# Sigma's chain and the blocks' chain in the first two stages of a four-layer metaformer: a PSUM bank of its own, one power for the inverses, another order on GpSimd, and a later split

### What is the reference?

```
# stage 0, on LayerNorm(x), for each image of n = 256 tokens
x0, x1, x2 = xf@w1 + b1, xf@w2 + b2, xf@w3 + b3
sim = x0[:, :, None] * x1[:, None, :]
feats = einsum('bn,bnm->bm', x2, softmax(sim, axis=1))
x = x + sigmoid(feats) * xf
# stage 1, on tn = LayerNorm(t); processed: for the 127 of an image's 256 tokens with the
# highest router weight w, (gelu(tn@W1 + b1)@W2 + b2) * w; 0 for the others
t = t + processed(tn) + tn
```

```
def step(i, carry):
    a, b, c = carry
    d = normalize(einsum('oihw,o,i,h->w', K, a*, b*, c*))
    c = normalize(einsum('oihw,o,i,w->h', K, a*, b*, d*))
    b = normalize(einsum('oihw,o,h,w->i', K, a*, c*, d*))
    a = normalize(einsum('oihw,i,h,w->o', K, b*, c*, d*))
# normalize(v) = v / (norm(v) + 1e-12)
```

### What does the change do?

Five things change.

- *seg3.* The inverses of the four norms were built one after the other, each as a power of one column. Now products of the norms, each with its 1e-12, are formed first, and one power of three columns gives the three factors for va, Mm and vc (minus1 has three columns for it). The result is the same up to rounding. It is used by the steps of all four stages with sigma.
- *GpSimd's order.* In stages 0 and 1 rstd comes first: rstd, seg1, seg2 in u=0 and rstd, seg3, front in u=1. In stage 5, seg3 was already behind rstd.
- *The bank.* In stages 0 and 1 the slots use bank 7, in stages 2 and 5 bank 6 as before. TensorE's wait for the split ahead of a slot goes (in stage 0 it moves behind the slot, before gate_rows, which reads the split values), and so does the wait for ScalarE's copy before the turn.
- *gate_rows* is divided: the rows are made before slot 2, the columns (gate_cols), which give a_rows, behind it.
- *The split* of a block moves from the end of the block two before it into the block just before it, behind ebias in stage 0 and behind the row's diagonal (L1737) in stage 1 (split_behind). The split before the loops of stages 0 and 1 goes.

The diff, without the repeats (the bank as an argument of times, contract and the slots, and the same renaming in the other stages):

```diff
@@ sigma's third segment on GpSimd @@
-                inverse(0, nrm[:, 0:1], None)
-                inverse(1, nrm[:, 1:2], factor(0))
-                mul(factor(3), factor(0), factor(1))
-                mul(factor(4), factor(3), factor(0))
-                inverse(5, nrm[:, 2:3], factor(4))
-                mul(factor(6), factor(4), factor(5))
-                mul(factor(7), factor(4), factor(6))
-                inverse(8, nrm[:, 3:4], factor(7))
-                mul(factor(9), factor(7), factor(8))
-                mul(factor(10), factor(9), factor(6))
+                link(pool.tensor_scalar(scl[:, 3:4], nrm[:, 0:1], 1e-12, None, ALU.add))
+                link(pool.tensor_scalar(scl[:, 0:1], scl[:, 3:4], 1e-12, nrm[:, 1:2], ALU.mult, ALU.add))
+                mul(scl[:, 4:5], scl[:, 3:4], scl[:, 0:1])
+                link(pool.tensor_scalar(scl[:, 5:6], scl[:, 4:5], 1e-12, nrm[:, 2:3], ALU.mult, ALU.add))
+                mul(scl[:, 6:7], scl[:, 4:5], scl[:, 5:6])
+                link(pool.tensor_scalar(scl[:, 1:2], scl[:, 6:7], 1e-12, nrm[:, 3:4], ALU.mult, ALU.add))
+                mul(scl[:, 2:3], scl[:, 1:2], scl[:, 5:6])
+                link(pool.tensor_tensor(scl[:, 7:10], scl[:, 0:3], minus1[:], ALU.pow))
@@ GpSimd's order in a block @@
-                    if s not in MOE and first_half:
+                    if s == 2:
                         seg1(step)
-                    if s in (0, 1) and second_half:
-                        seg3(step)
                     if s in MOE and (u == 0 or not wrap):
                         powers(i * 2 + (MOE0[s] + u + 1), s)
                     if u == 0:
                         prep(i * 2 + 2 - wrap, s_next)
                     elif not wrap:
                         prep(i * 2 + 3, s)
-                    if s in MOE and first_half:
+                    if s != 2 and first_half:
                         seg1(step)
                     if first_half:
                         seg2(step)
-                    if s not in (0, 1) and second_half:
+                    if second_half:
                         seg3(step)
@@ ScalarE and TensorE: the slots take the bank; 7 in stages 0 and 1, 6 elsewhere @@
-                    (slot1 if u == 0 else slot3)(i + STEP0[s])
+                    (slot1 if u == 0 else slot3)(i + STEP0[s], bank[7])
@@ TensorE, stage 0 @@
-            def gate_rows(b, u):
+            def gate_rows(u):
 
                 for j in range(2):
                     exact(bank[2 * u + j][:, :], rep_hi[:, j, :], rep_lo[:, j, :], u)
+
+            def gate_cols(u):
+
                 for t in range(NT):
                     ins = pe.matmul(bank[4 + u][:, t:t + 1], tokens(u, t), gcol[:, 1:2], start=True, stop=True)
                 ins.then_inc(a_rows, 1)
...
-                    pe.wait_ge(vt_ready, b + 2)
-                    (slot1 if u == 0 else slot3)(i + STEP0[s])
+                    (slot1 if u == 0 else slot3)(i + STEP0[s], bank[7])
                     if u == 0 or not wrap:
+                        pe.wait_ge(vt_ready, b + 2)
                         pe.wait_ge(block_done, b + 2)
-                        gate_rows(b + 1, 1 - u)
+                        gate_rows(1 - u)
                     if u == 0:
-                        slot2(i + STEP0[s])
-                    pe.wait_ge(ch_act, i * 3 + (3 * STEP0[s] + 4 + u))
+                        slot2(i + STEP0[s], bank[7])
+                    if u == 0 or not wrap:
+                        gate_cols(1 - u)
                     prep_ahead(prep, i, u, s, s_next, wrap)
@@ TensorE, stage 1 @@
-                    pe.wait_ge(vt_ready, b + (NB * s + 2))
-                    (slot1 if u == 0 else slot3)(i + STEP0[s])
+                    (slot1 if u == 0 else slot3)(i + STEP0[s], bank[7])
...
-                        slot2(i + STEP0[s])
-                    pe.wait_ge(ch_act, i * 3 + (3 * STEP0[s] + 4 + u))
+                        slot2(i + STEP0[s], bank[7])
+                    if u == 1 and wrap:
+                        pe.wait_ge(ch_act, i * 3 + (3 * STEP0[s] + 5))
@@ VectorE: the split of a block stands in the block before it @@
+            def split_behind(i, u, s, s_next, wrap):
+
+                if u == 0:
+                    prep_split(i * 2 + 1, s, 1)
+                elif wrap:
+                    prep_split(0, s_next, 0)
+                else:
+                    prep_split(i * 2 + 2, s, 0)
...
                     vec.tensor_tensor(ebias[:], xb1[:], phi[:], ALU.subtract).then_inc(a_bias, 1)
+                    split_behind(i, u, s, s_next, wrap)
                     ahead(prep_stats, i, u, s, s_next, wrap)
...
                     ahead(prep_norm, i, u, s, s_next, wrap)
-                    ahead(prep_split, i, u, s, s_next, wrap)
                     rewind()
```

More of the change, by code:

```diff
@@ L583, in seg2 @@
                 squares(2)
[L585 to L594, removed]
             def seg3(n):
@@ L634, in sigma @@
                 link(pool.tensor_tensor(nrm[:, 0:1], nsq[:, 0:1], half[:, 0:1], ALU.pow))
[L635 to L637 removed]
+                link(pool.tensor_scalar(scl[:, 0:1], nrm[:, 0:1], 1e-12, None, ALU.add))
+                link(pool.tensor_tensor(scl[:, 1:2], nsq[:, 0:1], minus1[:, 0:1], ALU.pow))
+                pool.tensor_tensor(invsig[:], scl[:, 0:1], scl[:, 1:2], ALU.mult).then_inc(sig_ready, 1)
             def prep(b, s):
@@ L856, in deform_stage @@
                     xr_out(n + 2, 2)
-                    slot1(b + STEP0[s])
+                    slot1(b + STEP0[s], bank[6])
                     ht_out(g + 2, (5 * u + 2) % 2, 2)
@@ L879, in deform_stage @@
                         z_out(z + 2, v, 2)
-                    slot2(b + STEP0[s])
+                    slot2(b + STEP0[s], bank[6])
                     if not wrap:
@@ L886, in deform_stage @@
                         z_out(z + 3, v, 3)
-                    slot3(b + STEP0[s])
+                    slot3(b + STEP0[s], bank[6])
                     if more:
@@ L933, in expert_stage @@
                         if s in STEP0 and q == 0:
-                            (slot1 if u == 0 else slot3)(i + STEP0[s])
+                            (slot1 if u == 0 else slot3)(i + STEP0[s], bank[6])
                         if s in STEP0 and u == 0 and q == 2:
-                            slot2(i + STEP0[s])
+                            slot2(i + STEP0[s], bank[6])
                         if s == 7 and more and not (wrap and u == 0) and q == 5:
@@ L968, in _ @@
             act.preload_act_table(ACT.Exp)
-            slot2(-1)
+            slot2(-1, bank[6])
             act.wait_ge(ch_pe, 2)
@@ L1017, in later_weights, with times, contract @@
                 pe.wait_ge(set_vec, 3)
-            def times(weights, vec):
+            def times(weights, vec, at):
                 for k in range(TAPS):
-                    ins = pe.matmul(bank[6][0:C, 256 + 2 * k:258 + 2 * k], weights(k), vec[:], start=True, stop=True)
+                    ins = pe.matmul(at[0:C, 256 + 2 * k:258 + 2 * k], weights(k), vec[:], start=True, stop=True)
                 ins.then_inc(ch_pe, 1)
-            def contract(vec):
-                m = bank[6][:, 280:280 + 2 * TAPS]
+            def contract(vec, at):
+                m = at[:, 280:280 + 2 * TAPS]
                 pe.matmul(m, vec[:, 0:1].to_broadcast([C, P]), U[:, 0:2, :].rearrange("p r k -> p (r k)"),
@@ L1274, in deform_stage @@
                     gather(n, 0, u)
-                    slot1(step)
+                    slot1(step, bank[6])
                     tap(2)
@@ L1305, in deform_stage @@
                     pe.wait_ge(vt_ready, b + (NB * s + 3) if more else NB * s + NB + 1)
-                    slot2(step)
+                    slot2(step, bank[6])
                     tap(7)
@@ L1316, in deform_stage @@
                     gather(n + 7, 7, u)
-                    slot3(step)
+                    slot3(step, bank[6])
                     if more:
```

56 lines of the change are left out of this document (29 added, 27 removed).

### What did one profiled run look like?

One profiled execution on the slowest core, in us unless ns is written; L12 is line 12 of the kernel. 1 busy time (PEld: TensorE's weight loads), 2 busy tenths in 40 slices (PEclk: granted clock), 3 DMA queues, 4 the chain that ended last, 5 costly groups with the idle time before them and its releaser, 6 DMA issues.

```text
span 1253.2 us, 17519 instructions
## 1 busy us (share of the span) xinstructions
PE 993.4 (79%) x4690; PEld 607.0 (48%) x4690; DVE 705.2 (56%) x2469; ACT 478.2 (38%) x903; POOL 458.7 (37%) x1308
## 2 busy tenths in 40 slices
PE   2444368877789899888888987779899566899998
PEld 2444356665455455554444444545555444444443
DVE  3555756554455555544366565667665543666653
ACT  1222201113544555544254444433434111466665
POOL 4555535654054333454542431125554310111010
PEclk9999999555799987988976787787877766899999
DMA  4400000000000000000000000000000000000000
GB/s 72 78 0 0 1 1 0 0 1 1 1 1 1 0 0 0 0 0 2 1 1 0 0 0 1 0 1 1 0 0 1 0 0 1 1 9 4 8 4 9
DMA packets 26340, 6.27 MB, mean 5 GB/s; under 512 B 24054, under 2 KB 26230, under 8 KB 26294
## 3 DMA queue, kind: packets, MB, share of 16 engines
q1 hardware_dynamic: 26294, 5.73, 2.5%
HBM read 4.68 MB, written 1.05 MB: 5 GB/s over the span
## 4 chain that ended last, share of the span: by engine, by line
PE 44%; issue 13%; DVE 10%; ACT 4%; POOL 2%; DVEq 0%; ACTq 0%; POOLq 0%
PE banks L1373 7%; PE banks L1200 6%; PE banks L1091 4%; PE banks L1092 3%; PE banks L1022 3%; PE banks L1500 3%; PE banks L1390 2%; PE banks L1397 2%; PE banks L1192 2%; DVE V L1651 2%; PE banks L1341 2%; DVE weighted L1913 2%; DVE summed L1917 2%; PE banks L1155 1%; PE banks L1176 1%
## 5 line engine op out<-in xcount | busy, mean ns | idle before, releaser
L903 ACT ACTIVATE scratch<-banks,b 128x512 f32<-128x512 f32 x224 | 144.6, 683 | 57.1 <-PE banks L1092 53.9
L1373 PE MATMUL banks<-scratch,W 128*64 128x512 f32 (+1 forms) x448 | 157.3, 688 | 0.5
L1808 DVE TENSOR_TENSOR scratch<-banks,XR 128x1024 f32<-128x1024 f32 x72 | 87.5, 1224 | 103.5 <-PE banks L1192 76.5
L1091 PE MATMUL banks<-VS,W_hi 128*128 128x512 f32 x240 | 121.8, 507 | 2.2 <-DVE X L1982 1.0
L643 POOL TENSOR_TENSOR rstd<-vareps,neghalf 128x4 f32<-128x4 f32 x64 | 67.5, 1054 | 136.8 <-DVE vareps L1639 131.2
L701 ACT ACTIVATE VS<-banks 64x256 fp32r<-64x256 f32 x112 | 42.5, 379 | 190.2 <-PE banks L1065 175.0
L1065 PE MATMUL banks<-ident,V 128*128 128x128 f32 x128 | 33.1, 348 | 93.8 <-DVE V L1651 90.7
L1092 PE MATMUL banks<-VS,W_lo 128*128 128x512 f32 x240 | 107.3, 447 | 0.0
L1913 DVE SCALAR_TENSOR_TENSOR weighted<-banks,b,cwide 128x512 f32<-128x512 f32 x72 | 53.9, 749 | 86.4 <-PE banks L1373 85.8
L1651 DVE TENSOR_SCALAR V<-X,moments,rstd 128x64 f32 (+1 forms) x256 | 62.9, 309 | 57.1 <-POOL rstd L643 35.5
L1200 PE MATMUL banks<-scratch,region 128*64 128x256 f32 x576 | 90.3, 440 | 3.6 <-DVE scratch L1808 3.6
(11 more groups left out here) (280 smaller groups left out, 2114.9 us busy)
## 6 DMA issues: line engine op xcount, KB each, us to landing
X<-in_x SPq DMA_DIRECT2D x8, 128.0 KB, 2.6
region<-in_L_ffn_W SPq DMA_DIRECT2D x2, 512.0 KB
out<-X SPq DMA_DIRECT2D x8, 128.0 KB, 2.0
W<-in_L_ffn_W SPq DMA_DIRECT2D x1, 512.0 KB
region<-in_L_ffn_W SPq DMA_DIRECT2D x2, 256.0 KB
scratch<-in_L_conv_kernel SPq DMA_DIRECT2D x2, 144.0 KB
W<-in_L_ffn_W SPq DMA_DIRECT2D x1, 256.0 KB
region<-in_L_ffn_w SPq DMA_DIRECT2D x2, 128.0 KB
```

Source lines behind the costliest of these rows:

```text
L903: act.activation(hid[:, c % 4, :], bank[c % 2][:, :], ACT.Gelu, bias=b1[s][:, w:w + 1]).then_inc(h_ready, 1)
L1091: pe.matmul(out, hi, VS[u][:], start=True, stop=False)
L1373: ins = pe.matmul(y, W2[s][:, w, :], hid[:, c % 4, :], start=opens, stop=closes, skip_group_check=True)
L1808: vec.tensor_tensor(S[:, k % 3], pair(p), xr, ALU.mult).then_inc(s_ready, 1)
```

### What were the times without the change?

| | |
|---|---|
| median of three runs | 1260.85 us (1257.79 to 1271.09) |
| profiled execution, own time | 1254.95 us |
| its span | 1253.2 us, 17519 instructions |
| mean granted TensorE clock | 0.841 |
| PE busy | 993.4 us, 79% |
| DVE busy | 705.2 us, 56% |
| ACT busy | 478.2 us, 38% |
| POOL busy | 458.7 us, 37% |
| chain that ended last | PE 44%, issue 13%, DVE 10%, ACT 4%, POOL 2% |

### Faster or slower?

The edit saved 3.5% of the run time.

The changed kernel takes 1217.29 us (median of 4 runs, 1212.94 to 1219.03), the kernel before 1260.13 (4 runs, 1257.79 to 1271.09): ratio 0.965, 95% interval 0.9607 to 0.9693. The forecast was 1217.5. The profiled executions are 1219.03 (span 1217.3) and 1254.95 (span 1253.2), only 35.9 us apart: for the kernel before it was faster than all four runs of the median, for the changed one the slowest of the four. So stages 0 and 1 are compared by the profiles, what comes behind them by medians too.

A forecast was written before the change was run, and what follows sets the result against it. Stage 0 was taken as bound by a chain between engines, with rstd behind sigma's segment on GpSimd, stage 1 nearly by TensorE alone. Median 1260.85 less 43.3 (24.5 stage 0, 18.8 stage 1) gave about 1217.5 us, range 1207 to 1229.

The forecast's parts named there:

- Part 1: Sigma's third segment on GpSimd: one power of three columns makes it 2.4 us shorter, about 5.8 in all.
- Part 5: Stage 0: VectorE newly waits for column products behind slot 2; a pair of blocks takes 24.5 us instead of 31.87.
- Part 4: Split moved behind ebias: its 0.86 us fits VectorE's wait for the exponentials in stage 0, with 0.3 left.
- Part 3: Sigma's products in bank 7: two TensorE waits go; the first slot's start some 4 us earlier is worth nothing by itself.
- Stage 1, 18.8 us: TensorE becomes the bound; three waits for V (17.2 us) and 4 x 0.4 at the turn go; bounds 14 and 19.5.
- The slack of 0.8 us: Stage 1, block u=1: V done 10.5 us after the turn, TensorE's products at 11.3, leaving 0.8.
- There rstd already stood ahead of it, so nobody waits for its end: Stages 2 and 5: twelve third segments 2.4 us shorter each, taken to give 0, bounds 0 to 3 us.
- the clock opens in stage 1: Rival: TensorE without gaps in stage 1 runs at the higher clock, 18 us more gained, 1199.5 us; chance 0.12.
- Stage 1 gives nothing: Rival: stage 1's small slack is lost and waits return, only stage 0 counts, 1236 us; chance 0.09.
- GpSimd stretches: Rival: GpSimd's operations lengthen beside VectorE's, slower above a factor of some 1.6; chance slower 0.03, about the same 0.04.
- The waits on the shared bank were not what held anything: Rival: in stages 0 and 1 only rstd's place counts; changes 2 us, chance included in the forecast's.

The follow-up runs named there:

- order_and_power: Kernel before with only GpSimd's new order and the new segment 3 (one power of three columns): 1228.31 us, ratio 0.9733.
- after_bank6: Changed kernel with sigma's slots back in bank 6 and TensorE's two waits restored: 1229.16 us, ratio 0.9738.
- before_again: The kernel before without an edit, run and profiled a second time: 1263.88 us, one run.
- after_old_seg3: Changed kernel with the old segment 3 (four powers of one column, six products): 1239.59 us, ratio 0.9815.
- power_only: Kernel before with the new segment 3 alone, rstd still behind it: 1242.03 us, ratio 0.9827.
- order_only: Kernel before with GpSimd's new order alone (rstd first): 1241.91 us, ratio 0.9826.
- again: The changed kernel without an edit, run and profiled once more: 1218.19 us, ratio 0.9652.
- after_split_back: Changed kernel with the split back at the end of the block two before and ahead of the loops: 1226.23 us, ratio 0.9718.
- after_cols_first: Changed kernel with the column products ahead of slot 2 again: 1205.12 us, ratio 0.9547.

### Why was the prediction right, and where not?

The mechanism held: a short power for the blocks stood behind sigma's long chain, and a block's products behind a split. The number was met to 0.2 us by luck, as two errors of some 6 us cancelled. By its steps:

- **Part 1**, 2.4 us less a segment, 5.8 in all: measured 6.0. The power of three columns took 0.89 (0.87 by the line). Of the three operations with swapped operands two took 0.27, as assumed, and one 0.37.
- **Part 5, the rate of stage 0.** The terms held: rstd ends 6.2 behind a first reduction (73.84 - 67.62), segment 1 with its handover and slot 2 take 5.0 (60.72 to 65.72). GpSimd was 0.9 later than reckoned: 0.2 in segment 3, 0.2 between it and the front, and 0.49 from the front, whose last row stands at 59.02, to rstd; the columns took 1.9, not 2.1. So the pair is 14.52 + 10.45 = 24.97, not 24.5, and the stage gave 23.2, not 24.5. VectorE waits 3.91 for the columns where 3.3 was the upper end.
- **Part 4**: the split was hidden as forecast, 0.21 us of the wait left where 0.3 was reckoned. What it missed is its reader: the padding on ScalarE in the last block, 1.6 us. The step named what stands behind the split on VectorE and not what waits for it elsewhere.
- **Part 3, "worth nothing by itself"** held: ahead of its slot 1 order_and_power has no wait in stage 1, and the whole bank is worth 1.4 to 1.6 us there. But for the change as a whole it is the condition of part 4: with the split late and the bank shared, slots wait 9.2 us (after_bank6).
- **Stage 1, 18.8 us**: measured 13.9, just under the lower bound of 14. Three pairs are 78.0 us (154.05 to 232.06) against 94.9: 16.9, where three waits and three times 0.4 at the turn had made 18.4; at the higher clock level TensorE is done early, and then V is what ends last (the two waits of 2.2). 1.6 is the padding. 1.7 is no effect of the change: in the first profile of the kernel before the last block ran partly at the higher level (turn to stage 2 10.65 us, in before_again 12.36).
- **The slack of 0.8 us** was mis-sized. V ends 10.9 us behind the turn of its block, not 10.5, and TensorE's block takes 11.2, so that 0.3 is left. The turns of this block and of the next, from TensorE's rows, and V from VectorE's:

```profile
193.22 0.69 PE L1050 MATMUL banks<-ident,V 128*128 128x128 f32 x2
...
203.09 1.01 DVE L1641 TENSOR_SCALAR V<-X,moments,rstd 128x64 f32 x4 [0.20 <-DVE XV L1753]
...
204.44 0.69 PE L1050 MATMUL banks<-ident,V 128*128 128x128 f32 x2
```

It was also reckoned for V alone. va of segment 3 has little more, by an estimate 0.9 us (the 2.4 of part 1 less 1.5): with the old segment slot 1 waits up to 1.5 (after_old_seg3). Its expectation put nothing on stage 1, and 5.5 us were lost there.

- **"There rstd already stood ahead of it, so nobody waits for its end"**, the 0 for stages 2 and 5, is the step that failed. The next slot 1 reads va, the end of the segment, in every stage with sigma; in stage 2 TensorE waited 2.5 us for it, once. In the last column of the table the three kernels with the old segment have 963.4, 966.8 and 967.5 (mean 965.9), the eight kernels with the new one besides the change 957.6 to 962.0 (mean 959.3): 6.6 us, beyond the bound of 3. Kernels that differ by the segment alone agree in the sign, though the medians' noise is of the size of a single such difference: 963.4 and 959.9 (before, power_only), 966.8 and 962.0 (order_only, order_and_power), 967.5 and 958.6 (after_old_seg3, again). Of the 6.6 us the profiles show a part in stage 2: from its first product to the first power of stage 3, 325.3, 329.7, 327.8 and 327.3 us with the old segment (both profiles of before, order_only, after_old_seg3) and 322.2 to 324.3 in the nine others, 3.7 us on average. The wait on slot 1 (2.5 against 0.2) is seen there. A longer stretch parts the two kinds more sharply, from GpSimd's power for the first block of stage 3 to that for the first block of stage 4: 193.7 to 194.1 us in the four with the old segment, 190.2 to 190.4 in six with the new, so 3.5 us belong to the segment. In the other three with the new one (order_and_power, after_split_back, after_cols_first) it is 184.2 to 184.8, and stage 3 has a granted clock of 0.83 to 0.85 in place of 0.76: 6 us that come and go with the clock. For the other 3 us the profiles have no stretch that separates the two kinds; the clock may be a part of them, and that stays open.
- **The sum**: 43.3 = 24.5 + 18.8 + 0 was forecast, 42.8 is measured: 37.1 in stages 0 and 1 by the profiles, and 5.8 from the last column (963.4 - 957.6).

Of the rivals, *the clock opens in stage 1* did not happen, though TensorE was busy 98.4 of 105.6 us: the granted clock is 0.63. The Trainium skill, "TensorE: Matmul & The Clock Gate", Part 1, has it that sustained activity releases the clock; nothing in stage 1 of this kernel bears that out beyond short stretches such as 171.79. *Stage 1 gives nothing* fell with 13.9 us. *GpSimd stretches*: its factor from stage 0 to stage 1 is 63.3 / 54.8 = 1.15, as before. *The waits on the shared bank were not what held anything* is true but for 1.4 to 1.6 us with the old place of the split, and false with the new one. Part 5 had named the columns as the new wait; after_cols_first shows that it was 12.6 us of avoidable time, and that no gain was set against it: the prediction priced the new wait, but never what the columns ahead of slot 2 would cost, which is nothing.

### What carries over to other kernels?

When a short operation stands behind a long chain on an in-order engine, put it first, but then ask who reads the end of that chain, in every stage that runs it; a chain with its first reader served is not free. When an operation moves, follow its readers on all engines, and what is queued behind them. When an engine waits for another in each round, put work that a third engine needs into that wait, not behind it: here that was one line, and worth 13 us beside the 43 of the whole change.

### What did the hardware show unexpectedly?

The granted clock of a stage that TensorE fills to 93% was no higher than that of one that it filled to 83% (0.63, against 0.68 before); second-layer products ran at 1.11 us for four through whole blocks without a gap, and at 0.66 in stretches of a few us. Nor does the mean granted clock of a stage tell how fast its products ran: in stage 1 it is 0.55 in before_again and 0.68 in before, with TensorE busy 98.0 and 98.3 us for the same 434 products, and 0.74 in after_bank6, where 437 of them took 102.95 us against 98.44 at 0.63.

One kernel's executions can be 8 us apart in the stages behind the second with the first two equal to 1 us (956.5 and 964.3 for the kernel before), while the two profiled executions of the changed kernel agree there to 0.1 us (957.6 twice). A profile whose execution is among the fastest or slowest of its kind shifts every comparison of spans.
